# Two attention layers on eight cores: layer 1's tokens, keys, queries and values from one matmul per block of layer 0's output, raw x as the keys of layer 0, a joint value product, and group statistics from one load

**Profile.** The page is one execution under the profiler, slowest core; times in us unless marked ns, Lnnn a source line. Parts: engine busy times, 40 slices in busy tenths (PEclk is TensorE's granted clock), DMA queues, the critical chain, the costliest instruction groups (busy, mean ns, idle before and its releaser), DMA issues.

```text
span 68.0 us, 1388 instructions; the slowest of 8 cores (65.3 to 68.0 us)
## 1 busy us (share of the span) xinstructions
PE 63.0 (93%) x529; PEld 48.5 (71%) x529; DVE 37.9 (56%) x92; ACT 31.8 (47%) x72; POOL 5.6 (8%) x12
## 2 busy tenths in 40 slices
PE   0989999999999999999999999999999999999920
PEld 0636778898887786876688776889788778677800
DVE  1032286748797565757146949987907667700330
ACT  0700194300578364288479240544856725967210
POOL 4700396000000000000000000000000000000000
PEclk9999999999999999999999999999999999999999
DMA  0893000000000000000000000000000000110011
GB/s 0 188 167 101 0 0 0 0 0 0 14 0 0 0 0 0 0 0 10 0 0 5 0 0 0 0 10 0 0 0 0 0 0 2 27 19 0 0 19 19
DMA packets 1538, 0.99 MB, mean 15 GB/s; under 512 B 1147, under 2 KB 1403, under 8 KB 1532
## 3 DMA queue, kind: packets, MB, share of 16 engines
q1 hardware_dynamic: 1276, 0.38, 3.4%
q10 hardware_dynamic: 256, 0.53, 3.2%
HBM read 0.78 MB, written 0.13 MB: 13 GB/s over the span
## 4 chain that ended last, share of the span: by engine, by line
PE 88%; DMA 5%; DVE 2%; issue 1%; ACT 0%; DVEq 0%
PE o_ps L418 27%; PE ring_a L378 17%; PE o_ps L335 13%; PE ring_b L401 12%; DMA x_quarters<-x_quarters_in 5%; PE ring_b L368 3%; PE ring_b L392 3%; PE ring_a L442 3%; PE ring_a L359 2%; PE ring_a L447 2%; PE o_ps L341 2%; PE ring_a L346 2%; PE ring_a L353 1%; PE ring_b L431 1%; DVE bn_parts L468 1%
## 5 line engine op out<-in xcount | busy, mean ns | idle before, releaser
L520 DVE TENSOR_REDUCE mx_part<-ring_a 128x2 f32<-128x512 f32 x32 | 21.6, 688 | 8.4 <-PE ring_a L378 8.3
L301 ACT ACTIVATE probs<-ring_b 128x512 f32<-128x512 f32 x32 | 17.7, 597 | 7.2 <-PE ring_b L401 7.2
L418 PE MATMUL o_ps<-probs,val 128*64 128x128 f32 x256 | 19.9, 283 | 0.0
L335 PE MATMUL o_ps<-zeros 128*128 128x256 bf16 x69 | 15.1, 356 | 1.6 <-DVE zeros L465 1.6
L418 PEld LDWEIGHTS o_ps<-probs,val 128*64 128x64 f32 x256 | 13.4, 136 | 3.8 <-issue 0.5
L378 PE MATMUL ring_a<-x_st,g_st 128*128 128x256 f32 x64 | 15.8, 341 | 0.0
L378 PEld LDWEIGHTS ring_a<-x_st,g_st 128*128 128x128 f32 x64 | 10.6, 212 | 2.7 <-issue 1.6
L401 PE MATMUL ring_b<-g_st,x_st 128*128 128x256 f32 x64 | 11.5, 291 | 0.0
L335 PEld LDWEIGHTS o_ps<-zeros 128*128 128x128 bf16 x69 | 7.7, 127 | 4.2 <-issue 1.6
L401 PEld LDWEIGHTS ring_b<-g_st,x_st 128*128 128x128 f32 x64 | 9.0, 190 | 0.7 <-ACT g_st L293 0.2
L273 ACT CAST g_st<-ring_a 128x256 fp32r<-128x256 f32 x8 | 3.0, 374 | 6.4 <-PE ring_a L359 6.3
(11 more groups left out here) (43 smaller groups left out, 35.2 us busy)
## 6 DMA issues: line engine op xcount, KB each, us to landing
x_rep<-x_rep_in ACTq DMA_DIRECT2D x1, 384.0 KB, 5.5
pack_a<-pack_a_in ACTq DMA_DIRECT2D x1, 129.5 KB, 3.3
x_quarters<-x_quarters_in SPq DMA_DIRECT2D x1, 128.0 KB, 3.1
out<-out_sb SPq DMA_DIRECT2D x4, 32.0 KB, 1.6
pack_b<-pack_b_in SPq DMA_DIRECT2D x1, 115.6 KB
```

The lines of the kernel that those rows point to most:

```text
L301: nc.scalar.activation(probs[j % NP][:, :], bank_b(s)[:, :], ACT.Exp, scale=SCALE[l])._wait_ge(b_full, in_b(s) + 1).then_inc(b_free, 1)
L335: nc.tensor.matmul(o_ps[0][:, BLOCK:BANK], zeros[:, 0:P], zeros[:, :], start=True, stop=True)
L418: last = nc.tensor.matmul(o_ps[g % NO][q * VW:(q + 1) * VW, 0:BLOCK // 2], val[l][:, kt, :], probs[O_ORDER.index(s) % NP][:, q0:q0 + BLOCK ...
L520: nc.vector.reduce_max(mx_part[l][:, tiles, k:k + 1], bank[:, :].rearrange("p (t k) -> p t k", k=BLOCK), AX)._wait_ge(a_full, in_a(s) + 1) ...
```

**Starting point.**

| what | before |
|---|---|
| time, median of 3 runs | 69.11 us |
| the profiled execution's own time | 69.5 us |
| span of the slowest core (6) in it | 68.0 us |
| spans of the 8 cores | 65.3 to 68.0 us |
| mean granted clock of the cores | 1.000 on six, 0.974 and 0.941 on two |
| PE / DVE / ACT / POOL busy | 63.0 / 37.9 / 31.8 / 5.6 us |
| of PE: filler matmuls (L335) | 15.1 us, 69 of them |

**Reference program.**

```python
# layer 0: group norm over 8 groups, then attention over all 1024 tokens
h = group_norm(x, gamma, beta)
q = h @ wq + bq; k = h @ wk + bk; v = h @ wv + bv          # 32 channels each
attn = softmax((q @ k.T) * C ** -0.5)                      # 1024 x 1024
x = h + (attn @ v) @ wp + bp
# layer 1: attention with 4 channels of query and key
q = x @ Wf + bf; k = x @ Wg + bg                           # 4 channels each
v = x @ Wh + bh                                            # 32 channels
out = gamma * (softmax(q @ k.T) @ v) + x
```

**Change tried.** The statistics' mean and variance come from one matmul with three columns instead of two matmuls after each other. Layer 0's keys are x as loaded, rounded and split before the statistics are known; the norm's scale goes into g_st as the scale of its copy out of PSUM. The normalised tokens h are made once, in float32, by VectorE, and one product per tile of 128 tokens gives layer 0's values together with what h contributes to layer 1's tokens, keys, queries and values (VH columns). At the end of layer 0, the turning matmul T multiplies by the packed weights of layer 1 in place of the identity, and two VectorE operations add the contribution of h: the result holds tokens, keys, queries and values of layer 1 with tokens on partitions. L splits the 4 key and 4 query channels into rounded parts, Y turns these to k_st and q_st. Layer 1's own W, G, V and K products are gone. M spreads the maximum over the stationary side and turns by the identity as the moving side. x_rep has 64 rows instead of 96 and comes in two halves; probs has 8 buffers instead of 4. The orders are new, with 24 fillers ahead of layer 0's scores, 14 between the layers and 3 at the end.

```diff
-X_LO = slice(C, 2 * C)
-G_LO = slice(2 * C, 3 * C)
+X_LO = slice(2 * C, 3 * C)
+G_LO = slice(C, 2 * C)
...
-NA, NB, NP, NO = 3, 3, 4, 2
+NA, NB, NP, NO = 3, 3, 8, 2
+KROWS = C + 1
+XROWS = STACK + 2
+COPIES = 2 * C
+GROUP = 32
+SELF = 0, C
+KEYS = C, C + D1
+KQ = C, C + 2 * D1
+VALUE = C + 2 * D1, 2 * C + 2 * D1
+TOKEN = VALUE[1]
+TURN = TOKEN + 1
+VALUE_COLS = slice(VALUE[0], VALUE[0] + VW)
+VH = VW + TOKEN
+V_TILES = ((0, 1, 2), (3, 4, 5), (6, 7))
+STATS = N // QUARTERS
...
-    "Z14@0 N0@0 Z3@0 N1@0 W0@0 Z10@0 G0@0 Z1@0 V0@0 G1@0 Z3@0 S2@0 S1@0 Z1@0 V1@0 Z3@0 S0@0 S3@0 Z1@0 S4@0 "
-    "Z2@0 G2@0 Z4@0 M0@0 Z1@0 S5@0 S6@0 "
-    "X0@0 X1@0 S7@0 X2@0 G3@0 O0@0 S8@0 M1@0 X3@0 O2@0 S9@0 X4@0 O1@0 S10@0 X5@0 O3@0 S11@0 X6@0 X7@0 O4@0 S12@0 "
-    "O5@0 T0@0 M2@0 S14@0 O6@0 S13@0 X8@0 X9@0 O7@0 Y0@0 S15@0 X11@0 O8@0 T1@0 X10@0 O9@0 M3@0 "
-    "W0@1 O10@0 X12@0 X13@0 O11@0 Y1@0 G0@1 X14@0 X15@0 T2@0 O12@0 O13@0 S0@1 G1@1 O14@0 V0@1 Y2@0 O15@0 "
-    "S4@1 T3@0 Z2@0 S1@1 Z5@0 Y3@0 Z1@0 S2@1 Z4@0 G2@1 Z1@0 K0@1 Z4@0 S3@1 V1@1 S5@1 G3@1 Z3@0 M0@1 Z6@0 S6@1 "
-    "X0@1 S7@1 X1@1 X2@1 S8@1 O0@1 M1@1 X3@1 O2@1 O1@1 S9@1 X4@1 X5@1 S10@1 O3@1 S11@1 X6@1 X7@1 O4@1 S12@1 O5@1 "
-    "M2@1 S13@1 O6@1 T0@1 S14@1 X8@1 O7@1 S15@1 X10@1 X9@1 X11@1 T1@1 O8@1 M3@1 O9@1 X12@1 X13@1 O10@1 O11@1 "
-    "X14@1 X15@1 O12@1 T2@1 O13@1 O14@1 O15@1 T3@1 "
+    "Z9@0 E0@0 Z6@0 N0@0 W0@0 Z9@0 G0@0 G1@0 G3@0 V1@0 S0@0 S3@0 V2@0 S1@0 S2@0 G2@0 V0@0 S7@0 M0@0 S6@0 S4@0 X0@0 "
+    "X1@0 X2@0 S5@0 S9@0 O0@0 O1@0 M1@0 S11@0 X3@0 S8@0 S10@0 X4@0 X5@0 O2@0 O3@0 O4@0 M2@0 S13@0 X6@0 S12@0 X7@0 "
+    "X8@0 T0@0 S15@0 X9@0 S14@0 O5@0 O6@0 O7@0 O8@0 O9@0 X10@0 T1@0 X11@0 Y0@0 M3@0 O10@0 O11@0 Y1@0 X12@0 X13@0 "
+    "X14@0 S1@1 T2@0 S0@1 X15@0 O12@0 O13@0 O14@0 O15@0 Y2@0 T3@0 S6@1 S2@1 Z5@0 Y3@0 Z5@0 S3@1 S4@1 S5@1 Z4@0 M0@1 "
+    "S7@1 S9@1 X0@1 X1@1 S10@1 X2@1 S11@1 M1@1 O0@1 O1@1 X3@1 S8@1 X4@1 X5@1 S13@1 S12@1 X6@1 M2@1 X7@1 S14@1 S15@1 "
+    "X8@1 X9@1 O2@1 O3@1 O4@1 O5@1 O6@1 O7@1 M3@1 X10@1 X11@1 T1@1 T0@1 X12@1 O8@1 O9@1 O10@1 O11@1 X13@1 X14@1 T2@1 "
+    "X15@1 O12@1 O13@1 O14@1 O15@1 Z3@0 T3@1 "
...
+DVE_ORDER = (
+    "x0@0 x1@0 x3@0 x2@0 G0@0 G1@0 G3@0 S0@0 S3@0 S1@0 S2@0 F0@0 G2@0 S7@0 S6@0 S4@0 S5@0 F1@0 S9@0 S11@0 S8@0 S10@0 "
+    "F2@0 S13@0 S12@0 T0@0 L0@0 S15@0 S14@0 F3@0 T1@0 Y0@0 L1@0 Y1@0 S1@1 T2@0 L2@0 S0@1 Y2@0 T3@0 L3@0 S6@1 S2@1 "
+    "Y3@0 S3@1 F0@1 S4@1 S5@1 S7@1 F1@1 S9@1 S10@1 S11@1 S8@1 F2@1 S13@1 S12@1 S14@1 S15@1 F3@1 T1@1 T0@1 T2@1 T3@1 "
+).split()
+POOL_ORDER = (
+    "c0@1 l3@0 l0@0 l1@0 l2@0 f0@0 "
...
-            sp.dma_start(x_quarters[:, :], xq_in).then_inc(xq_loaded, 16)
-            sp.dma_start(pack_b[:, :], b_in).then_inc(b_loaded, 16)
+            sp.dma_start(x_stats[:, :], xq_in).then_inc(xq_loaded, 16)
+            sp.dma_start(x_rep[:, half(0)], x_in[:, half(0)]).then_inc(x_loaded[0], 16)
+            sp.dma_start(x_rep[:, half(1)], x_in[:, half(1)]).then_inc(x_loaded[1], 16)
+            sp.dma_start(pack_c[:, :], c_in).then_inc(c_loaded, 16)
...
+                    nc.scalar.copy(x_st[0:COPIES, half(i)], x_rep[:, half(i)])._wait_ge(
+                        x_loaded[i], 16).then_inc(hi_done, 1)
...
+                    nc.scalar.activation(g_st[:, block_cols(i)], bank_a("G" + s[1:])[0:XROWS, 0:BLOCK], ACT.Copy,
+                                         scale=gn_scale[0:XROWS, :])._wait_ge(
+                        a_full, in_a("G" + s[1:]) + 1).then_inc(hi_done, 1)
...
+                    nc.scalar.copy(k_st[0:GROUP, block_cols(i)], bank_a(f"Y{i}@0")[0:GROUP, 0:BLOCK])._wait_ge(
+                        a_full, in_a(f"Y{i}@0") + 1).then_inc(k_made, 1)
...
+                    pe.wait_ge(avg_kept, 1)
+                    nc.tensor.matmul(gn_ps[:, 0:3], avg[:, :], off_row[:, :], start=True, stop=True)._wait_ge(
+                        gn_step, GN_SPREAD).then_inc(gn_mean, 1)
...
+                    gate(nc.tensor.matmul(bank[0:XROWS, 0:BLOCK], w_nat, h[:, block_cols(i)], start=True, stop=True),
...
+                        last = nc.tensor.matmul(bank[:, place_in_bank * VH:(place_in_bank + 1) * VH], h[:, tile(t)], w_vh,
+                                                start=True, stop=True)
...
+                        made = in_a(f"G{b}@0") + 1
+                        queries, keys = g_st, x_st
+                    else:
+                        wait_once(k_made, K_ORDER.index(f"K{k}@1") + 1)
+                        made = in_a(f"Y{b}@0") + 1
+                        queries, keys = q_st[0:ONE, :], k_st[0:ONE, :]
...
+                        last = nc.tensor.transpose(bank[:, tile(t)],
+                                                   mx[l][:, i, t:t + 1].bitcast(F32).to_broadcast([P, P]), ident[:, :])
...
+                        turn = nc.tensor.matmul(bank[:, 0:2 * TURN], o_sb[g % NO][:, :], w_c("turn"), start=True,
+                                                stop=True)
...
+                        last = nc.tensor.transpose(bank[:, tile(t)], kq[:, i * BLOCK_TILES + t, :].bitcast(F32),
+                                                   ident[:, :])
...
+            nc.vector.tensor_tensor(off_row[:, 0:1], bn_row[:, 0:1], near, ALU.subtract)._wait_ge(
+                gn_step, GN_ROW).then_inc(gn_step, 1)
...
+            nc.vector.scalar_tensor_tensor(out=off_row[:, 2:3], in0=off_row[:, 0:1], scalar=off_row[:, 0:1],
+                                           in1=var_eps[:, :], op0=ALU.mult, op1=ALU.add)._wait_ge(
+                var_ready, 2).then_inc(gn_step, 1)
...
+            nc.vector.tensor_scalar(group_var[:, :], gn_ps[:, 0:1], gn_ps[:, 1:2], gn_ps[:, 2:3], ALU.mult,
+                                    ALU.add)._wait_ge(gn_mean, 1).then_inc(var_done, 1)
...
+                    nc.vector.tensor_scalar(h[0:C, block_cols(i)], x_rep[0:C, block_cols(i)], gn_scale[0:C, 0:1],
+                                            gn_shift[0:C, 0:1], ALU.mult, ALU.add)._wait_ge(
+                        x_loaded[i * BLOCK // HALF], 16).then_inc(h_made["dve"], 1)
...
+                    nc.vector.tensor_copy(places(0, GROUP), pairs)._wait_ge(
+                        a_free, in_a("T" + s[1:]) + 1).then_inc(kq_high, 1)
+                    nc.vector.tensor_copy(places(2 * D1, GROUP + D1), pairs).then_inc(kq_split, 1)
...
+                    nc.vector.tensor_tensor(places(D1, GROUP + 2 * D1), pairs, places(0, GROUP).bitcast(F32),
                                             ALU.subtract)._wait_ge(
+                        kq_high, L_ORDER.index(s) + 1).then_inc(kq_split, 1)
...
+                    nc.vector.tensor_copy(q_st[0:GROUP, block_cols(i)], bank_a(s)[GROUP:2 * GROUP, 0:BLOCK])._wait_ge(
                         a_full, in_a(s) + 1).then_inc(a_free, 1)
...
+                            out=tokens[:, kt, 0:TOKEN], in0=turned[:, t, 0:TOKEN], scalar=recs[:, t:t + 1],
+                            in1=vh[:, kt, VW:VH], op0=ALU.mult, op1=ALU.add)
...
+                    nc.gpsimd.tensor_tensor(x_st[X_LO, block_cols(i)], x_rep[0:C, block_cols(i)],
+                                            x_st[0:C, block_cols(i)].bitcast(F32), ALU.subtract)._wait_ge(
+                        hi_done, HI_ORDER.index(f"h{i * BLOCK // HALF}@0") + 1).then_inc(lo_made["pool"], 1)
...
+    for at, weight, bias in ((SELF[0], np.eye(C, dtype=f), np.zeros(C, f)), (KEYS[0], L1_conv_Wg, L1_conv_bg),
+                             (KEYS[1], L1_conv_Wf, L1_conv_bf), (VALUE[0], L1_conv_Wh, L1_conv_bh)):
+        for t in range(BLOCK_TILES):
+            put_c("turn", t * VW, t * TURN + at, weight)
+        put_c("token", 0, at, weight)
+        put_c("token", C, at, line(bias))
```

More of the change, by code:

```diff
@@ L54 @@
 BLOCK_SLOTS = SLOTS // BLOCKS
-MAX_PARTS = N // BLOCK
-NA, NB, NP, NO = 3, 3, 4, 2
+HALVES = N // HALF
+NA, NB, NP, NO = 3, 3, 8, 2
[13 more added lines that the diff above has]
+STATS = N // QUARTERS
+JOBS = (
+    tuple((b, tuple(range(BLOCKS))) for b in range(BLOCKS)),
+    ((0, (0, 1, 2, 3)), (1, (0, 1, 2, 3)), (2, (0, 1, 2, 3)), (3, (0, 1, 2, 3))),
+)
 def columns(pack):
@@ L64, in columns, with block_tiles @@
     return out, at
[L67 to L70, removed]
+Q_COLS, Q_WIDTH = columns((("x", STATS), ("gn", 2), ("near", 1)))
+B_COLS, B_WIDTH = columns((("qn", KROWS), ("k0", XROWS), ("v0", KROWS), ("p0", VW)))
+C_COLS, C_WIDTH = columns((("turn", 2 * TURN), ("token", TOKEN), ("gamma", 1)))
 def block_cols(b):
     return slice(b * BLOCK, (b + 1) * BLOCK)
+def block_tiles(b):
+    return slice(b * BLOCK_TILES, (b + 1) * BLOCK_TILES)
 PE_ORDER = (
[9 rows of a table removed]
[7 rows of a table added]
 ).split()
-RING_A = [s for s in PE_ORDER if s[0] in "WGSTY"]
-RING_B = [s for s in PE_ORDER if s[0] in "VMXK"]
+RING_A = [s for s in PE_ORDER if s[0] in "GSTY"]
+RING_B = [s for s in PE_ORDER if s[0] in "VMX"]
 O_ORDER = [s for s in PE_ORDER if s[0] == "O"]
+ACT_ORDER = (
[3 rows of a table added]
+).split()
+DVE_ORDER = (
[3 rows of a table added]
+).split()
+POOL_ORDER = (
+    "c0@1 l3@0 l0@0 l1@0 l2@0 f0@0 "
+).split()
 def parse(s):
```

(130 more changed lines are left out.)

512 lines of the change are left out of this document (277 added, 235 removed), and 6 rows, old and new, of the table ACT_ORDER.

**Predicted.** It took two TensorE-supplied stretches of scores and outputs, with two dependency chains ahead, to bound the kernel. Gains 4 + 1.5 + 2 - 0.5 = 7.0 us gave 62.1 us; allowing a little less, 62.4 us, range 60.2 to 65.2.

**Effect.** Run time went down by 4.2%.

| what | before | after |
|---|---|---|
| time, median | 69.03 us (68.19 to 69.26, 4 runs) | 65.58 us (65.45 to 66.16, 4 runs) |
| ratio, 95% interval | | 0.958 (0.945 to 0.971) |
| profiled execution: time, span of the slowest core | 69.5, 68.0 us | 66.16, 64.6 us |
| spans of the 8 cores | 65.3 to 68.0 us | 58.8 to 64.6 us |

The change makes the kernel faster by 3.45 us, where 6.6 were forecast. S is now L460, X L483, O L509, G L431 and V L440; L589 answers to the earlier trace rows.

A forecast was written before the change was run, and what follows sets the result against it.

The forecast's parts named there:

- The start: Ahead of layer 0's first X: shorter chain brings it from 18.5 us to about 14.5, a gain of 4.
- One matmul less in the statistics: Start of layer 0: one statistics matmul instead of two takes out a round of 1.2 us.
- The split of raw x: Start of layer 0: splitting raw x before the statistics shortens the chain to the first S, about 1 us.
- the four S of the first maximum: Before layer 0's first M: four maxima, 2.8 us in all, asked for at once by the new order.
- Between the layers: Layer 0's last O to layer 1's first X: some 5.5 us instead of 7.0, a gain of 1.5.
- Layer 0's stretch: Layer 0's 21.4 us stretch: layer 1's W, G and V products go, about 2 us; broader M returns 0.5.
- a broader M: Counted against the products removed from layer 0's stretch: it gives back 0.5 us.
- Layer 1's stretch: Layer 1, 46.9 to 64.6 us: same X, O, S, M and T, so left at 17.7 us.
- The way to the other side: Fewer fillers halve the clock for most of layer 1's stretch: up to 15 us, ending near 72; slower 0.05.

**Why the prediction was wrong: the start.**

The prediction was 62.4 us, in 60.2 to 65.2; the time is 65.58 us. The direction was right; the size fell short, and the sum held two large errors of opposite sign: the start was 6.3 us later than forecast, and layer 1's stretch was 2.4 us shorter. Without that second, unforeseen gain the miss would have been 2.4 us larger; that it wasn't is luck.

**The start (failed).** The prediction had the first X of layer 0 (the score products that ScalarE exponentiates) at 14.5 us instead of 18.5, a gain of 4, because one statistics matmul goes and raw x is split early. On the slowest core, core 3, the first X comes at 20.8 us, a loss of 2.3. The step that failed is the silent one, that TensorE's matmuls would take there about what they took before. The change computes layer 0's query product and its joint value product from 33 rows (32 channels and a one) in place of 128, and in float32, which makes two matmul records of each; the value product also has 136 columns in place of 64. With 33 rows, five of eight cores stay at the lower level, 1.2 GHz, until 24 us or later, where every core of the kernel before had left it by 17.4; the three that reached the upper level earlier fell back to the lower one at about 12 us. With zero rows added up to 128, and the same columns and number of matmuls, every core is at the upper level from 11 us on, the first X comes at 15.8 us or earlier and the kernel takes 59.09 us. This is the main cause of the missing gain: 6.5 us between 33 and 128 rows. The other way round, the kernel before with these products cut to 32 rows (which leaves out their weight and token parts, and so changes values as well) goes from 68.6 to 71.9 us.

The doubled records are the second cause. With 33 rows and both operands rounded, so that each of these products is one record again, all cores are at the lower level up to the first X, but it comes at 16.2 us, and the kernel takes 61.12 us. The two gains overlap, as both are taken from the same matmuls.

Of the 6.5 us, not all is the level. At a change between narrow and wider products the weight load no longer goes on under the matmul before it. In the kernel before with 32 rows, eight such changes took 1.3 of the 2.2 us by which the first X moved on the slowest core; at that price, 0.16 us, the six changes ahead of the first X of the kernel after are about 1 us (an estimate).

Busy time doesn't tell 33 rows from 128: TensorE was busy for 5.00 of the 5.00 us from 7 to 12 with either, and the slowest core rose in them with 128 rows alone. The Trainium skill says in "TensorE: Matmul & The Clock Gate", Part 1, that the default is the throttled state and that how busy TensorE has recently been releases it. The trace agrees that a core starts at the lower level (the first nine fillers take 2.08 us on every core, nine later ones 1.16 on a core that has risen), but not that busy time alone decides: core 3 was busy for 17.0 of 17.0 us from 7 to 24 us and stayed low. The same page says in Part 2 of the weight load that its timing scales with the column count and that the row count doesn't matter. The trace agrees for a single load at one level (187 ns for the joint value product with 33 rows, 188 with 128), and the matmuls behave alike (six query products in 1.50 us with 33 rows, 1.51 with 128); through the level and the changes, the rows were worth 6.5 us here.

**What the start was to gain (not realised).** One matmul less in the statistics was to give 1.2 us. The norm's scale and shift were ready 0.9 us earlier, but the first load also landed 0.9 us earlier, so the round gave nothing on the slowest core. Its statistics matmul, whose operand was ready at 4.55 us, began at 5.59 behind six fillers, and nine more at the lower level held the first query product to 8.79 us, where a core at the upper level began it at 7.7. The split of raw x was to leave the chain, for 1 us; on core 0, at the upper level, the first S (the score products for the maxima) still waited 0.70 us for GpSimd's part of it. And the four S of the first maximum do not stand at once in the new order, as the prediction had it: one V stands between them, and a G, a V and another S between them and M, where the old order had one V, then an S, a G and fillers. From the first S to M it took 5.4 us before and 6.6 after (3.4 with 128 rows).

**Between the layers (right).** From layer 0's last output product to layer 1's first X, 5.5 us were forecast instead of 7.0; measured 5.7 on all cores.

**Layer 0's stretch (right direction, too small).** The prediction took 1.5 us off 21.4, for removed products less a broader M. It fell by 1.9 us, to 19.5, with its first 5 us at the lower level; with 128 rows it is 17.0 us, 4.4 less than before. The removed products account for part, and the runs of output matmuls, which went from 15 to 5, are the likely rest; this is not shown, as in this layer it was not run apart.

**Layer 1's stretch (failed).** The prediction left it unchanged, since it has the same kinds of work; it fell from 17.7 to 15.3 us. Its order had changed: 12 runs of output matmuls became 4, which needs the 8 buffers of probs. With these runs broken up into 14 and all else kept, the stretch went from 15.3 to 18.5 us, 0.32 us for each run; 8 runs less at that price are 2.6 us, against 2.4 measured. With grouping and 8 buffers alone in the kernel before only 0.5 us came, with TensorE waiting for maxima in place of it. So, as far as these runs show, the grouping pays where the maxima are ahead, as the kernel after has them.

**The way to the other side.** The prediction saw the fall of the clock to half as the strongest danger, but put it in layer 1's stretch and on the number of fillers. It was in the start, and 16 fillers put back made the time longer, 69.75 us, and left seven cores low. The price put on it doesn't add up either: 15 us on top of 62 are 77, and not the 72 named.

In the profiled spans the gain of 3.4 us is thus 2.4 us in layer 1's stretch, 1.9 in layer 0's and 1.3 between the layers, less 2.3 lost at the start; rounding leaves 0.1.

**What to carry to other kernels.**

When a product is packed into fewer rows, its duration at a given level stays, but TensorE may stay at the lower level: before taking old durations for a new start, pad the contraction with zero rows to 128 and time that, since it costs no columns. Order is work too: count how often TensorE changes from scores to outputs, and group the outputs where the buffers and the maxima allow it. Where a stretch's matmuls take twice what the same shape takes elsewhere, believe the durations over a clock column that shows 1.00 with no earlier step on record, and over a busy share.

**What the runs showed of the hardware that was not expected.**

- With 33 used rows in the query and value products of the start, five of eight cores stayed at the lower level to 24 us or later, the slowest of them busy for 17.0 of 17.0 us from 7 us on; with 128 rows, 95 of them zero, all were at the upper one by 11. The S matmuls with 98 rows between them were the same in both.
- The clock column showed 1.00 for cores whose matmuls took 1.22 us per four S; on a core where it showed 0.50 they took 1.22 as well, and 0.71 at 1.00. Here a lower mean clock (0.916, 0.942) marked the faster cores, since only a core that had risen could fall on record.
- Between products of 32 rows and of 128 at the lower level, each change cost 0.16 us (8.26 against 6.98 us over eight changes), with the weight load idle for 0.22 us where it otherwise ran ahead.
- The moment at which a core rises differs from core to core: in the kernel before the first X came at 15.9 to 18.5 us, and all later stretches were equal to 0.1 us. A time taken over the slowest of eight cores pays for the latest rise.
- A run of output matmuls (64 columns of weights, 128 moving) between score matmuls costs 0.32 us beyond its own time, with no wait shown in the trace.
